# Graph attention with residual norm: adj - 1 is added to the score before the relu, and the relu stays in PSUM

### What is the reference?

```python
e_struct = einsum('bid,bjd,rd->bijr', x, x, a_rel)
e_time   = einsum('bijt,rt->bijr', cos(adj[..., None] * time_w), t_rel)
e     = leaky_relu(e_struct + e_time, negative_slope=0.2)
sel   = take_along_axis(e, clip(adj - 1, 0, 4)[..., None], -1)[..., 0]
alpha = softmax(where((adj >= 1) & (adj <= 5), sel, -9e15), -1)
x     = layernorm(x + einsum('bij,bjd->bid', alpha, x), axis=-1)
```

### What was edited?

VectorE's first operation of a tile now reads the score out of PSUM, adds adj - 1 and writes a buffer in SBUF (`near_sb`, four of them). ScalarE's relu waits for that and writes over the score in its own bank. VectorE's second operation adds both. TensorE transposes x ahead of the first transpose of the turn and turns back one step later; ScalarE has its relus later in the turn; VectorE takes all adds of adj - 1 earlier, and `residual` and the row statistics are cut into pieces. The functions `high`, `rest`, `signed`, `exponents` and `copy_pT` are as before, and so is ScalarE's order up to the loop over the batches from 1 on.

```diff
--- before.py
+++ after.py
@@ -25,6 +25,7 @@
     ADJBUF = 4
     YBUF = 4
     RING = 3
+    NEARBUF = 4
     LAST = B - 1
     WARM_UP = 6
     NEG = -9000000000000000.0
@@ -93,7 +94,8 @@
         adj_sb = [sb(f"adj_sb{k}", [P, NT, N], i32) for k in range(ADJBUF)]
         x_sb = [sb(f"x_sb{k}", [P, NT, D], f32) for k in range(XBUF)]
         y_sb = [sb(f"y_sb{k}", [P, NT, D], f32) for k in range(YBUF)]
-        lift_sb = [sb(f"lift_sb{k}", [P, N], f32) for k in range(RING)]
+
+        near_sb = [sb(f"near_sb{k}", [P, N], f32) for k in range(NEARBUF)]
 
         whole = [sb(f"whole{k}", [P, 2, N], f32) for k in range(2)]
         halves = [sb(f"halves{k}", [P, 4, N], f32r) for k in range(2)]
@@ -487,13 +489,15 @@
             score(0, 2)
             score(0, 3)
             for b in range(LAST):
+                if b >= 1 and b + 2 < B:
+                    transpose_x(b + 2)
                 transpose_p(b, 0)
                 score(b + 1, 0)
+                if b == 0:
+                    transpose_x(2)
+                transpose_p(b, 1)
                 if b >= 1:
                     turn_back(b - 1)
-                if b + 2 < B:
-                    transpose_x(b + 2)
-                transpose_p(b, 1)
                 score(b + 1, 1)
                 transpose_p(b, 2)
                 if b == 0:
@@ -571,11 +575,8 @@
                               root_a[:]).then_inc(high_ready, 1)
 
             def lift(b, t):
-                at = NT * b + t
-                act.wait_ge(score_done, at + 1)
-                if at >= RING:
-                    act.wait_ge(low_ready, at - RING + 1)
-                nc.scalar.activation(lift_sb[at % RING][:], score_bank(b, t), ACT.Relu, bias=c_lift[:],
+                act.wait_ge(adj_added, NT * b + t + 1)
+                nc.scalar.activation(score_bank(b, t), score_bank(b, t), ACT.Relu, bias=c_lift[:],
                                      scale=LIFT).then_inc(lift_ready, 1)
 
             def exponents(b, t):
@@ -641,16 +642,16 @@
             copy_oT(0)
             for b in range(1, LAST):
                 copy_pT(b, 0)
-                lift(b + 1, 0)
                 exponents(b, 3)
                 copy_pT(b, 1)
-                lift(b + 1, 1)
+                lift(b + 1, 0)
                 copy_pT(b, 2)
                 copy_pT(b, 3)
+                lift(b + 1, 1)
                 if b + 2 < B:
                     high(b + 2)
+                exponents(b + 1, 0)
                 lift(b + 1, 2)
-                exponents(b + 1, 0)
                 lift(b + 1, 3)
                 exponents(b + 1, 1)
                 exponents(b + 1, 2)
@@ -766,18 +767,19 @@
                     dve.wait_ge(first_adj_in[t], 16)
                 elif t == 0:
                     dve.wait_ge(adj_in[b % ADJBUF], 16 * (b // ADJBUF) + (0 if b % ADJBUF == 0 else 16))
+                dve.wait_ge(score_done, at + 1)
+                if at >= NEARBUF:
+                    dve.wait_ge(low_ready, at - NEARBUF + 1)
+                nc.vector.scalar_tensor_tensor(near_sb[at % NEARBUF][:], adj_sb[b % ADJBUF][:, t, :], -1.0, score_bank(b, t),
+                                               ALU.add, ALU.add).then_inc(adj_added, 1)
+
+            def add_lift(b, t):
+                k, at = b % 2, NT * b + t
                 dve.wait_ge(lift_ready, at + 1)
-                lifted = lift_sb[at % RING][:]
-                nc.vector.scalar_tensor_tensor(lifted, adj_sb[b % ADJBUF][:, t, :], -1.0, lifted, ALU.add,
-                                               ALU.add).then_inc(adj_added, 1)
-
-            def add_score(b, t):
-                k, at = b % 2, NT * b + t
-                dve.wait_ge(adj_added, at + 1)
                 if b >= 2:
                     dve.wait_ge(p_ready, NT * (b - 2) + t + 1)
                 nc.vector.tensor_tensor_reduce(out=e_sb[k][:, t, :], in0=score_bank(b, t),
-                                               in1=lift_sb[at % RING][:], scale=-SLOPE * BIG, scalar=3.0e38,
+                                               in1=near_sb[at % NEARBUF][:], scale=-SLOPE * BIG, scalar=3.0e38,
                                                op0=ALU.add, op1=ALU.min,
                                                accum_out=low_all[:, at:at + 1]).then_inc(low_ready, 1)
 
@@ -792,13 +794,14 @@
                 dve.wait_ge(p_ready, NT * b + NT)
                 nc.vector.reciprocal(inv_sum[b % 2][:], sum_all[:, NT * b:NT * b + NT]).then_inc(inv_ready, 1)
 
-            def residual(b):
+            def residual(b, lo, hi):
                 k, ky = b % 2, b % YBUF
-                dve.wait_ge(inv_ready, b + 1)
-                dve.wait_ge(o_done, b + 1)
-                if b >= YBUF:
-                    dve.wait_ge(stored[ky], 16 * (b // YBUF))
-                for t in range(NT):
+                if lo == 0:
+                    dve.wait_ge(inv_ready, b + 1)
+                    dve.wait_ge(o_done, b + 1)
+                    if b >= YBUF:
+                        dve.wait_ge(stored[ky], 16 * (b // YBUF))
+                for t in range(lo, hi):
                     nc.vector.scalar_tensor_tensor(y_sb[ky][:, t, :], o_ps[:, t, :], inv_sum[k][:, t:t + 1],
                                                    x_sb[b % XBUF][:, t, :], ALU.mult, ALU.add).then_inc(y_added, 1)
 
@@ -871,29 +874,45 @@
             dve.wait_ge(c_done, 1)
             nc.vector.tensor_scalar(c_lift[:], o_ps[:, 1, 0:1], LIFT / BIG, None, ALU.mult).then_inc(c_ready, 1)
             nc.vector.tensor_copy(c_rel[:], o_ps[:, 1, 0:R]).then_inc(c_ready, 1)
-            for t in range(NT):
-                add_adj(0, t)
-                root_of_a(t)
-                add_score(0, t)
+            add_adj(0, 0)
+            root_of_a(0)
+            add_adj(0, 1)
+            add_lift(0, 0)
+            root_of_a(1)
+            add_adj(0, 2)
+            add_lift(0, 1)
+            root_of_a(2)
+            add_adj(0, 3)
+            add_lift(0, 2)
+            root_of_a(3)
+            add_lift(0, 3)
             for b in range(LAST):
                 add_adj(b + 1, 0)
-                add_score(b + 1, 0)
                 if b >= 1:
-                    residual(b - 1)
-                invert_sums(b)
+                    invert_sums(b)
+                    residual(b - 1, 0, 2)
+                    row_stats(b - 1, 0, 1)
+                add_lift(b + 1, 0)
                 if b == LAST - 1:
-                    row_stats(b - 1)
+                    residual(b - 1, 2, 4)
+                    row_stats(b - 1, 1, 4)
                     moments(b - 1)
                 add_adj(b + 1, 1)
-                add_score(b + 1, 1)
+                add_adj(b + 1, 2)
+                add_adj(b + 1, 3)
+                if 1 <= b < LAST - 1:
+                    residual(b - 1, 2, 3)
+                add_lift(b + 1, 1)
+                if 1 <= b < LAST - 1:
+                    residual(b - 1, 3, 4)
                 if b + 2 < B:
                     rest(b + 2)
-                add_adj(b + 1, 2)
-                add_score(b + 1, 2)
-                add_adj(b + 1, 3)
+                if b == 0:
+                    invert_sums(0)
+                add_lift(b + 1, 2)
                 if 1 <= b < LAST - 1:
-                    row_stats(b - 1, 0, 2)
-                add_score(b + 1, 3)
+                    row_stats(b - 1, 1, 2)
+                add_lift(b + 1, 3)
                 if 1 <= b < LAST - 1:
                     row_stats(b - 1, 2, 4)
                     moments(b - 1)
@@ -906,7 +925,7 @@
             dve.wait_ge(off_step, 1)
             nc.vector.scalar_tensor_tensor(off_b[:], low_all[:], SCORE_MAX, off_a[:], ALU.is_gt,
                                            ALU.mult).then_inc(off_step, 1)
-            residual(LAST - 1)
+            residual(LAST - 1, 0, 4)
             dve.wait_ge(off_step, 2)
             nc.vector.scalar_tensor_tensor(off_b[:], low_all[:], -SCORE_MAX, off_b[:], ALU.is_lt,
                                            ALU.max).then_inc(off_step, 1)
```

### What does the profiler show before the change?

How to read it: one execution, slowest core, us unless ns; L and a number is a source line. 1 busy time by engine, 2 the same in 40 slices (tenths; PEclk the granted TensorE clock), 3 DMA queues, 4 the chain that set the end, 5 groups by cost and what they waited for, 6 DMA issues and landing times.

```text
span 156.3 us, 2906 instructions
## 1 busy us (share of the span) xinstructions
PE 148.6 (95%) x738; PEld 104.2 (67%) x738; DVE 138.1 (88%) x459; ACT 139.6 (89%) x296; POOL 82.1 (53%) x130
## 2 busy tenths in 40 slices
PE   7989999999999999999999999999999999999960
PEld 7635467584857667594957768584957768584950
DVE  5779869989898989989898989989898999989991
ACT  3589999999999999999999999999999999997850
POOL 2100120385583739386583739376583749478363
PEclk9999999999999999999999999999999999999998
DMA  4999975092754638393654538293550020202205
GB/s 132 302 366 364 362 281 217 9 314 79 248 154 142 210 114 282 73 309 92 239 164 149 189 109 299 70 290 110 216 184 6 0 69 0 69 0 71 67 0 143
DMA packets 25456, 25.38 MB, mean 162 GB/s; under 512 B 857, under 2 KB 17246, under 8 KB 25438
## 3 DMA queue, kind: packets, MB, share of 16 engines
q1 hardware_dynamic: 25408, 25.17, 49.2%
q10 hardware_dynamic: 30, 0.01, 0.0%
HBM read 20.98 MB, written 4.19 MB: 161 GB/s over the span
## 4 chain that ended last, share of the span: by engine, by line
PE 88%; DVE 5%; ACT 2%; issue 2%; POOL 1%; DVEq 0%; ACTq 0%
PE oT_ps L450 33%; PE pT_ps L442 17%; PE ring L433 8%; PE ring L435 8%; PE ring L434 8%; PE o_ps L459 4%; PE xT_ps L411 4%; PE ring L429 2%; PE pT_ps L472 2%; ACT lift_sb L578 1%; DVE y_sb L829 1%; DVE y_sb L802 1%; ACT p_sb L586 1%; POOL y_sb L376 1%; DVE stats L834 0%
## 5 line engine op out<-in xcount | busy, mean ns | idle before, releaser
L771 DVE SCALAR_TENSOR_TENSOR lift_sb<-adj_sb,lift_sb 128x512 f32<-128x512 int32 x64 | 46.2, 723 | 9.6 <-ACT lift_sb L578 9.6
L450 PE MATMUL oT_ps<-pT_sb,x_sb 128*128 128x512 f32 x120 | 54.0, 593 | 0.0
L586 ACT ACTIVATE p_sb<-e_sb,low_all 128x512 f32<-128x512 f32 x64 | 46.6, 736 | 1.4 <-DVE low_all L779 1.4
L578 ACT ACTIVATE lift_sb<-ring,c_lift 128x512 f32<-128x512 f32 x63 | 44.0, 698 | 3.1 <-PE ring L429 0.8
L779 DVE CUSTOM_DVE_ANT_0 e_sb<-ring,lift_sb 128x512 f32<-128x512 f32 x63 | 43.2, 686 | 1.6
L442 PEld LDWEIGHTS pT_ps<-ident,p_sb 128*128 128x128 f32 x256 | 30.3, 141 | 13.1 <-ACT p_sb L586 6.3
L450 PEld LDWEIGHTS oT_ps<-pT_sb,x_sb 128*128 128x128 f32 x120 | 22.6, 189 | 23.4 <-issue 21.6
L442 PE MATMUL pT_ps<-ident,p_sb 128*128 128x128 f32 x256 | 36.2, 273 | 0.9 <-ACT p_sb L586 0.9
L594 ACT COPY pT_sb<-pT_ps 128x512 f32<-128x512 f32 x64 | 35.9, 589 | 1.2 <-PE pT_ps L442 1.2
L339 POOL TENSOR_SCALAR halves<-halves,a_sign 128x1024 fp32r<-128x1024 f32 x14 | 20.9, 1490 | 29.2 <-DVE halves L787 29.2
L354 POOL TENSOR_SCALAR y_sb<-y_sb,neg_mean,rstd 128x128 f32<-128x128 f32 x56 | 30.1, 550 | 1.5
(11 more groups left out here) (103 smaller groups left out, 134.1 us busy)
## 6 DMA issues: line engine op xcount, KB each, us to landing
adj_sb<-in_adj_dram SPq DMA_DIRECT2D x15, 1024.0 KB, 5.5
x_sb<-in_x_dram SPq DMA_DIRECT2D x16, 256.0 KB, 5.8
out_dram<-y_sb SPq DMA_DIRECT2D x15, 256.0 KB, 2.3
adj_sb<-in_adj_dram SPq DMA_DIRECT2D x4, 256.0 KB, 5.2
out_dram<-y_sb SPq DMA_DIRECT2D x2, 128.0 KB, 2.1
w_rows<-in_L_gnn_time_w_dram ACTq DMA_DIRECT2D x1, 1.2 KB
a_rows<-in_L_gnn_a_rel_dram ACTq DMA_DIRECT2D x1, 2.5 KB
t_rows<-in_L_gnn_t_rel_dram ACTq DMA_DIRECT2D x1, 1.2 KB
```

What stands on the lines that cost most here:

```text
L450: last = nc.tensor.matmul(oT_ps[:], x_sb[b % XBUF][:, c, :], pT_sb[b % 2][:, c, :, :], start=(c == 0), stop=(c == NT - 1))
L578: nc.scalar.activation(lift_sb[at % RING][:], score_bank(b, t), ACT.Relu, bias=c_lift[:], scale=LIFT).then_inc(lift_ready, 1)
L586: nc.scalar.activation(p_sb[k][:, t, :, :].rearrange("p c q -> p (c q)"), e_sb[k][:, t, :], ACT.Exp, bias=low_all[:, at:at + 1], scale=-1. ...
L771: nc.vector.scalar_tensor_tensor(lifted, adj_sb[b % ADJBUF][:, t, :], -1.0, lifted, ALU.add, ALU.add).then_inc(adj_added, 1)
```

### What were the times without the change?

| | before |
|---|---|
| median of 3 runs | 158.39 us (158.21 to 158.54) |
| profiled execution, its own time | 158.07 us |
| span of the profile | 156.3 us |
| TensorE matmuls busy | 148.6 us (95%) |
| VectorE busy | 138.1 us (88%) |
| ScalarE busy | 139.6 us (89%) |
| GpSimd busy | 82.1 us (53%) |
| VectorE idle ahead of the add of adj - 1, for the relu | 9.6 us |
| mean of one add of adj - 1, relu, add of the score | 723, 698, 686 ns |
| granted TensorE clock, mean | 0.996 |

### What was expected?

TensorE was taken to bound the steady batches. To 158.4 us the prediction added 1.0 for the start and 0.5 for the steady batches, nothing for the end: 159.9 us, range 158.4 to 162.3.

### What happened to the run time?

The edit cost 1.1% of the run time.

The changed kernel took 160.02 us (159.69 to 160.53, 4 runs) beside 158.31 us for the kernel before on the same chip: ratio 1.0109, 95% interval 1.0086 to 1.0131, 1.7 us slower. The profiled execution of the changed kernel took 160.06 us, its span is 158.2 us (156.3 before).

The account below looks back on a forecast made before the run.

Parts of the forecast that it names:

- TensorE sets the pace in the steady turns: Steady batches: TensorE is busy in all 8.83 us, its work unchanged, so 14 such batches can't become shorter.
- The start costs 1.0 us, for good: Start: relus waiting for VectorE move the first weighting from 17.54 to about 18.6, 1.0 us a saturated TensorE can't win back.
- The sum behind 14.3: Start: VectorE's eight operations of 0.65 us from 8.1 on; the first relu of batch 1 can't start before about 14.3.
- 0.5 us in the steady turns: Steady batches: TensorE may be held up waiting for GpSimd's signed copy, 0 to 0.15 us per batch, say 0.5 in all.
- a loop of 8.9 us: Steady batches, fourth score to the next: VectorE's pieces, 1.6 us on GpSimd, 4.7 of TensorE's stream; 8.9 beside 8.83 us.
- The end should hold: End of the kernel: claimed to take as long as before, adding nothing to the sum.

### Why was the prediction right in its sum, and where it missed?

The forecast was 159.9 us (158.4 to 162.3), slower with 0.72; measured were 160.02, beside 158.31 before. Tiles are named (batch, number in the batch). The main cause of the loss is that ScalarE's relu now waits for VectorE's first add, and in the first turn and the last one exponents and copies that TensorE needs stand behind such a relu in ScalarE's strict order. The proof is twofold: with the batches 0, 1 and 15 put back to the old way the kernel took 158.31 us (ratio 1.0005, 0.9995 to 1.0014), and with the changed operations kept on every tile and only ScalarE's order altered at both ends, exponents and copies ahead of the relus that wait, it took 158.48 us (ratio 1.0012, 0.9994 to 1.0030).

**TensorE sets the pace in the steady turns: right.** The turn is 8.82 us before and after, and TensorE is busy in all of it. VectorE's waits for the relu fell from 9.6 us to 0.9, and that was worth nothing: from the first to the last weighting the kernel before took 123.47 us and the changed one 123.34.

**The start costs 1.0 us, for good: right in the size, and only in part in its working.** I had reckoned that the relu of tile (1,0) would start at about 14.3, the exponent behind it at 14.9 and the first weighting at 18.6; they started at 14.43, 15.02 and 18.61. From the first score it took 11.62 us instead of 10.65, 0.97 more. With batches 0 and 1 alone put back to the old way it was 10.68 again and the span fell by 1.0 us, so the saturated TensorE had indeed won nothing back; the median of the times fell by 0.5 us only, and about 0.3 us of the rest lies outside the span, for a reason that no run shows. The sum behind 14.3 doesn't come out as written: eight operations of 0.65 us from 8.1 on end at 13.3. In the trace the eight, with the small ones between them, took from 8.19 to 13.71, and the add of (1,0) itself, which I had not counted, 0.68 more, to 14.39. Nor was this the wait that cost most. ScalarE was free for that relu only at 14.29, so VectorE held it back by 0.14 us more. The larger part had arisen ahead of it: the fourth relu of batch 0, which I named as one that waits but gave no price, waited 0.42 us, and the exponent of (0,1) behind it already started 0.80 us late. That both limits end 0.14 us apart is luck. What I left out is that it isn't one relu: when the exponents of (0,1) and (0,2) and a copy were put ahead of the relus of (0,3) and (1,0), the relu of (1,1) waited 0.64 us with the copies behind it and the start was as long as ever, 11.63 us. Only with the copies ahead of it as well did it fall to 10.71.

**0.5 us in the steady turns: wrong, it was nothing.** I reckoned a loop of 8.9 us from a batch's fourth score round to the next one's, with 1.6 us for GpSimd's signed copy and its handovers. In the steady turn shown it took 2.51 us on VectorE (I had 2.64), 1.23 to the end of GpSimd's copy and 4.79 of TensorE's stream from the load that needs the copy to the end of the next fourth score (I had 4.7): 8.53 in a turn of 8.82, and 0.29 us between the end of the copy and the load that needs it. The copy took 1.12 us, where it had taken 1.49 in the kernel before. An estimate from these rows: with 1.49 us the 0.29 would have been gone, 0.29 - 0.37 = -0.08 us. So most of the 0.4 us by which the loop was reckoned too long is GpSimd's duration, which I took from the profile before as fixed, though it depends on what VectorE reads meanwhile.

**"The end should hold": wrong, it cost 0.94 us.** I looked at the steady turn and at the start, gave no reason for the end, and took it to be a steady turn that stops. In the last turn there is no x to transpose and no remainder, the rest of batch 13's residual and statistics comes in one block ahead of the last three adds, and the relu of (15,1) waits 1.54 us for the first add of its tile while the exponent of (15,0), ready since 141.0, stands behind it and starts at 143.54. The turn-back of batch 14 then starts 5.48 us after the weighting instead of 4.54. With batch 15 and the last turn put back to the old way it was 4.54 again; with only that exponent put ahead of that relu, 4.83.

The two misses, 0.5 us too much and 0.94 too little, partly cancelled: forecast was a rise of 1.5 us, measured were 1.7 in the median and 1.9 in the span of the profile. A sum that fits is no proof of its terms: the direction rests on the start, and that the total came within 0.1 us is in part luck.

On the strict order of ScalarE's queue, the Trainium skill, TensorE: Matmul & The Clock Gate, section "Architectural detail: the array is 16× 32×32, not 1× 128×128", says that the queues of ScalarE and VectorE are strictly first in, first out. The traces agree: in the changed kernel an exponent whose input was there at 141.0 starts only at 143.54, behind the waiting relu ahead of it, which started at 142.95; put ahead of that relu, it left 4.83 us instead of 5.48 to the turn-back.

### What carries over to other kernels?

An added crossing between two engines cost nothing here while other work filled it, and its price showed where the pipeline fills and drains; cost the first and the last turn by their own timelines, not as copies of a steady one. In an engine that works in order, put what is ready and feeds the critical engine ahead of what still waits for a crossing, and look for the next waiting operation before counting the gain. Here, where TensorE is busy in all of a turn, removing nearly all of VectorE's waits for the relu bought nothing.

### What I had not expected of the hardware

GpSimd became faster though none of its instructions changed. The groups of the kernel before (mean ns of one after the bar):

```profile
L354 POOL TENSOR_SCALAR y_sb<-y_sb,neg_mean,rstd 128x128 f32<-128x128 f32 x56 | 30.1, 550 | 1.5
L339 POOL TENSOR_SCALAR halves<-halves,a_sign 128x1024 fp32r<-128x1024 f32 x14 | 20.9, 1490 | 29.2 <-DVE halves L787 29.2
L348 POOL TENSOR_TENSOR rstd<-var_eps,half_neg 128x4 f32<-128x4 f32 x15 | 20.5, 1365 | 1.3
```

and those of the changed kernel:

```profile
L356 POOL TENSOR_SCALAR y_sb<-y_sb,neg_mean,rstd 128x128 f32<-128x128 f32 x56 | 24.5, 452 | 1.5
L341 POOL TENSOR_SCALAR halves<-halves,a_sign 128x1024 fp32r<-128x1024 f32 x14 | 15.7, 1123 | 62.0 <-DVE halves L789 62.0
L350 POOL TENSOR_TENSOR rstd<-var_eps,half_neg 128x4 f32<-128x4 f32 x15 | 15.6, 1038 | 1.2
```

GpSimd was busy for 82.1 us before and 66.2 after, and for 65.8 in the kernel with the exchanged operations and the old orders, so it is the operations and not the orders. What changed is that VectorE's add of adj - 1 had two inputs in SBUF and now has one of them in PSUM. The kernel with batches 0 and 1 alone in the old way has both kinds in one execution, and its timeline shows the first signed copy, under such adds, and the next one, with the score read from PSUM:

```profile
19.14 1.48 POOL L342 TENSOR_SCALAR halves<-halves,a_sign 128x1024 fp32r<-128x1024 f32 x1 [12.98 <-DVE halves L807]
...
20.29 0.87 DVE L782 SCALAR_TENSOR_TENSOR near_sb<-adj_sb,near_sb 128x512 f32<-128x512 int32 x1
...
29.41 1.11 POOL L342 TENSOR_SCALAR halves<-halves,a_sign 128x1024 fp32r<-128x1024 f32 x1 [8.79 <-DVE halves L807]
```

In the steady turn of the kernel before, the signed copy (71.95 to 73.44) began under such an add (71.77 to 72.45), and the next one, at 73.10, took 0.87 us instead of 0.68 while the copy was still running.

The Trainium skill, SBUF — State Buffer, section "SBUF: two separate sides", has it that a VectorE operation with two SBUF inputs and a GpSimd operation that reads SBUF take turns on a shared pair of ports, and that "the other fully blocks". The traces agree nearly: a wait until the end of that add at 72.45 and 1.12 us of work of its own would end at 73.57, and the copy ended at 73.44; the next add, if it waited for that end and then took its 0.68 us, would end at 74.12, and it ended at 73.97.

ScalarE's relu took 665 ns in the mean writing to PSUM and 698 writing to SBUF. VectorE's add of adj - 1 took 686 ns in the mean with the score out of PSUM and 723 with both inputs in SBUF; the medians are 687 and 688, so the difference lies in the adds of 0.87 us under GpSimd's copy. VectorE's busy time fell by 2.8 us in all (138.1 to 135.3) and ScalarE's by 1.5 (139.6 to 138.1), none of which reached the time.
